# Own adjacency rows loaded once in natural layout and turned on TensorE, with the inside softmax in three parts

### Which function is being tuned?

```python
# layer 0: N = 4096, F = 256
A = (adj != 0).astype(x.dtype)
hidden = x @ W + b
x = layernorm(x + A @ hidden / jnp.sum(A, axis=0)[:, None])
# layer 1: attention; b = edge_encoding = adj, mask = same graph (ptr)
a = jnp.where(mask, (x @ Wq.T + bq) @ (x @ Wk.T + bk).T * scale, 0.0)
scores = (a + adj + adj) * jnp.where(mask, 1.0, -1000000.0)
x = layernorm(x + (jax.nn.softmax(scores, axis=-1) * mask) @ (x @ Wv.T + bv))
```

### What does the change do?

The dense own rows' columns of chunk 1 and the small own rows' blocks are no longer loaded from the transposed matrix. The natural rows are loaded early (the four 1 MB blocks of the small rows, the two of the dense rows, and the dense rows' inside part in one go), turned to 0/1 in bf16 by DVE, and TensorE turns each 128x128 tile by a product with a bf16 identity; ACT copies the result to at or own_at. The host puts the own rows first in chunk 1 rather than chunk 0. Degree blocks of three groups are compared and counted by DVE in one instruction. The small rows' whole softmax, and the natural rows, lie before the end of the products. The inside softmax of the dense rows is taken in three parts (chunks 0 and 1, chunk 2, chunk 3), each shifted by its own maximum and multiplied by the values on its own, and joined by weights at the end.

```diff
-    OWN = (0, 1, DT, DT + 1)
+    OG = 1
+    OT = OG * GT
+    OWN = (OT, OT + 1, DT, DT + 1)
-    PT = 4
+    PT = 2
-    STREAM = chunk("product", 0, range(GROUPS)) + chunk("own", DG, LARGE)
-    STREAM += mixed(chunk("product", 1, range(GROUPS)), degrees_of(0)) + chunk("product", 3, LARGE)
-    STREAM += degrees_of(1) + chunk("product", 2, range(DG + 2)) + degrees_of(2)
-    STREAM += chunk("product", 2, range(DG + 2, GROUPS)) + mixed(chunk("product", 3, SMALL), degrees_of(3))
-    STREAM += chunk("own", DG, SMALL[:2]) + [("natural", i, h) for i, h in NATURAL[:QT]] + chunk("own", DG, SMALL[2:])
-    STREAM += degrees_of(DG) + [("natural", i, h) for i, h in NATURAL[QT:]]
+    STREAM = products(0, 0, 1, 2, 3, 4) + nat[0] + products(0, 5, 6) + nat[1] + products(0, 7)
+    STREAM += products(OG, 0) + deg_[0][0] + products(OG, 1) + deg_[0][1] + products(OG, 2) + deg_[0][2] + products(OG, 3) + nat[2]
+    STREAM += products(OG, 4) + deg_[1][0] + products(OG, 5) + nat[3] + products(OG, 6) + own[0] + products(OG, 7) + own[1] + nat[4]
+    STREAM += products(3, 0) + own[2] + products(3, 1) + nat[5] + products(3, 2) + own[3] + products(3, 3) + own[4] + products(3, 4) + deg_[1][1]
+    STREAM += products(2, 0) + deg_[1][2] + products(2, 1) + deg_[DG][0] + deg_[DG][1] + products(2, 2) + deg_[DG][2] + deg_[2][0]
+    STREAM += products(2, 3) + deg_[2][1] + products(2, 4) + deg_[2][2] + products(2, 5) + deg_[3][0] + products(2, 6) + deg_[3][1]
+    STREAM += products(2, 7) + deg_[3][2] + products(3, 5, 6, 7)
...
-                    if kind == "own" and g > DG:
-                        sp.dma_start(slot[:, :, 0:QW], adj_t[r, g, :, :, 0:QW]).then_inc(raw_loaded[n % RAW], 16)
+                    if kind == "own" or (kind == "product" and r == OG):
+                        tiles = len(counts_degree(g)) if kind == "own" else GT
+                        sp.dma_start(slot[:, 0:tiles, QW:CW], adj_t[r, g, :, 0:tiles, QW:CW]).then_inc(raw_loaded[n % RAW], 16)
...
+                def turn(i, half, t, bank, col):
+                    return nc.tensor.matmul(ps[:, bank, col:col + P], kept[i][half][:, (t % DT) * P:(t % DT + 1) * P], ident_b[:],
+                                            start=True, stop=True)
+                def turn_dense(g):
+                    for e in range(QT):
...
+                        for q in range(GT):
+                            last = turn(e, g // DG, GT * g + q, TURN_BANK[k % TURN], q * P)
+                        last.then_inc(nat_ps, 1)
...
+                    if r == OG and g + 1 < GROUPS:
+                        turn_dense(g + 1)
...
-                for i in range(PT):
-                    transpose_probs(i)
-                for i in range(2 * DG):
-                    weighted_keys(i)
...
-                values(O_BANK, (uT_hi, uT_lo), o_ps)
-                keep_busy(PT_BANK[2], tT_hi[:, 0, 0:P], tT_hi[:, 0, :], 36)
...
+                keys_and_scores(2)
+                transpose_probs(1)
+                weighted_keys(0)
...
+                set_values(0)
+                weighted_keys(4)
+                weighted_keys(5)
...
+                set_values(1)
...
+                weighted_keys(6)
+                weighted_keys(7)
+                set_values(2)
...
+                def take_dense(k, g):
...
+                    for e in range(QT):
+                        act.wait_ge(nat_ps, QT * g + e + 1)
+                        nc.scalar.copy(at[:, k % AT, :, e * P:(e + 1) * P],
+                                       ps[:, TURN_BANK[(QT * g + e) % TURN], :].rearrange("p (q w) -> p q w", w=P)).then_inc(at_own_ready, 1)
...
-                    if n in OWN_DEGREES:
-                        for q in range(QT):
-                            last = ts(item[:, q, :], item[:, q, :], 0.0, None, ALU.not_equal, ALU.add,
+                    if n in FUSED:
+                        for q in counts_degree(g):
+                            last = ts(item[:, q, cols], item[:, q, cols], 0.0, None, ALU.not_equal, ALU.add,
                                       accum_out=degp[:, GT * g + q, r:r + 1])
```

More of the change, by code:

```diff
@@ L77, in gnn_then_graph_attention, with fused_through @@
     LAST = [max(k for k, (r, _) in enumerate(ORDER) if r == c) for c in range(DG)]
-    OWN_DEGREES = [n for n in places("degree") if STREAM[n][2] == DG]
-    COUNTED = [n for n in places("product", "own", "degree") if STREAM[n][2] <= DG and n not in OWN_DEGREES]
+    FUSED = [n for n in places("own", "degree") if STREAM[n][0] == "own" or STREAM[n][2] in (0, 1, DG)]
+    COUNTED = [n for n in places("product", "degree") if STREAM[n][2] <= DG and n not in FUSED]
     DEGREES = [n for n in COUNTED if STREAM[n][0] != "product"]
+    def fused_through(n):
+        return sum(c <= n for c in FUSED)
     def counted_through(n):
@@ L183, in gnn_then_graph_attention @@
         sp_ = sba("sp_", [P, QT, P], F32)
-        attention.close()
+        sba("fill_p", [P, DT * QW - 4 * KT * QW - QT * 2 * F - 2 * QW - QT * P], F32)
+        pT_hi = sba("pT_hi", [P, PT, 2 * QW], F32R)
+        pT_lo = sba("pT_lo", [P, PT, 2 * QW], F32R)
+        res = sba("res", [P, 2 * QT, F], F32)
+        assert 4 * PT * QW + 2 * QT * F == (DT - GT) * F
+        attention.close()
+        suT_hi, suT_lo, fin = sT_hi, sT_lo, res
+        keys = ExitStack()
+        sbk = tensors(keys)
+        kn = [sbk(f"kn{r}", [P, GT, 2 * F], F32R) for r in range(DG - 1)] + [kn_last]
+        keys.close()
         general = ExitStack()
@@ L234, in gnn_then_graph_attention @@
         var_ready = sem("var_ready")
+        ovar_ready = sem("ovar_ready")
+        own_rstd_ready = sem("own_rstd_ready")
         fvar_ready = sem("fvar_ready")
         xt_loaded = [sem(f"xt_loaded{g}") for g in range(GROUPS)]
-        x_loaded = sem("x_loaded")
+        x_loaded = [sem(f"x_loaded{g}") for g in range(DG)]
         b0_loaded = sem("b0_loaded")
@@ L408, in _ @@
             with sp.If(flag == 0):
-                for n, (kind, r, g) in enumerate(STREAM):
+                for n, item in enumerate(STREAM):
+                    kind, r, g = item
                     if n >= RAW:
@@ L530, in keys_low, with block_own @@
                     rows = slice(GT * r, GT * (r + 1))
-                    nc.gpsimd.tensor_tensor(kn[:, rows, F:2 * F], xk[:, rows, :], kn[:, rows, 0:F].bitcast(F32),
+                    nc.gpsimd.tensor_tensor(kn[r][:, :, F:2 * F], xk[:, rows, :], kn[r][:, :, 0:F].bitcast(F32),
                                             ALU.subtract).then_inc(kn_lo_ready, 1)
+                def block_own(u):
+                    for h in range(2):
+                        rows = slice(h * GRAPH, (h + 1) * GRAPH)
+                        other = slice((1 - h) * GRAPH, (2 - h) * GRAPH)
+                        last = nc.gpsimd.memset(sadj[rows, u, other], -OUTSIDE)
+                    last.then_inc(sadj_ready, 1)
                 def mask_own(i):
@@ L648, in _, with turn_small, own_products @@
             with pe.If(flag == 0):
-                def own_products(t, group, start, stop):
+                def turn(i, half, t, bank, col):
[3 more added lines that the diff above has]
+                    for e in range(QT):
+                        k = QT * g + e
+                        pe.wait_ge(*((inside_edges, QT) if g < DG else (nat_ready, QT)))
+                        if k >= TURN:
+                            pe.wait_ge(at_own_ready, k - TURN + 1)
+                        for q in range(GT):
+                            last = turn(e, g // DG, GT * g + q, TURN_BANK[k % TURN], q * P)
+                        last.then_inc(nat_ps, 1)
+                def turn_small(first, count):
+                    for k in range(first, first + count):
+                        half = 2 * k // DT
+                        pe.wait_ge(nat_ready, QT * (2 + half))
+                        if k >= TURN:
+                            pe.wait_ge(own_taken, k - TURN + 1)
+                        else:
+                            pe.wait_ge(at_own_ready, QT * GROUPS - TURN + 1 + k)
+                        for h in range(2):
+                            for u in range(QT):
+                                last = turn(QT + u, half, 2 * k + h, OWN_TURN_BANK[k % TURN], h * QW + u * P)
+                        last.then_inc(own_ps, 1)
+                def own_products(g):
+                    pe.wait_ge(own_taken, 2 * (g + 1))
+                    t = GT * (g % DG)
                     for q in range(GT):
@@ L724, in weighted_keys @@
                 def weighted_keys(i):
+                    part = SET[i // 2]
+                    first, end = SET_PAIRS[part]
                     pe.wait_ge(pT_lo_ready, i + 1)
+                    if i == first:
+                        pe.wait_ge(*((scores, 2), (scores, 5), (held_ready, QT))[part])
                     if i % 2 == 0:
@@ L790, in _ @@
                         pe.wait_ge(sums_free, 2 if r == DG - 1 else 4)
+                    if (r, g) == (0, GROUPS - 1):
```

(167 more changed lines are left out.)

551 lines of the change are left out of this document (309 added, 242 removed).

### What did one profiled run look like?

The page is one execution under the profiler, slowest core; times in us unless marked ns, Lnnn a source line. Parts: engine busy times, 40 slices in busy tenths (PEclk is TensorE's granted clock), DMA queues, the critical chain, the costliest instruction groups (busy, mean ns, idle before and its releaser), DMA issues.

```text
span 265.0 us, 4601 instructions; the slowest of 8 cores (256.5 to 265.0 us)
## 1 busy us (share of the span) xinstructions
PE 232.7 (88%) x1782; PEld 226.9 (86%) x1782; DVE 163.0 (62%) x287; ACT 146.9 (55%) x375; POOL 53.2 (20%) x58
## 2 busy tenths in 40 slices
PE   7399999999999999999399999988793996779980
PEld 7498999999999999999399998988793996679970
DVE  2359797335541671334448896577575965998754
ACT  2347628914996572498876458252621679258410
POOL 1039999100000000000003300003014300660011
PEclk9779999999979999999979999999998899999797
DMA  5999999999999979999999998999699559930001
GB/s 115 287 335 291 272 314 334 333 341 352 314 315 324 339 244 331 315 335 338 346 346 341 319 343 324 331 329 331 247 295 294 184 141 249 333 142 1 2 28 61
DMA packets 14878, 71.67 MB, mean 270 GB/s; under 512 B 1922, under 2 KB 5250, under 8 KB 7810
## 3 DMA queue, kind: packets, MB, share of 16 engines
q1 hardware_dynamic: 14850, 71.31, 82.5%
HBM read 70.78 MB, written 0.52 MB: 269 GB/s over the span
## 4 chain that ended last, share of the span: by engine, by line
PE 39%; DMA 24%; DVE 21%; ACT 9%; POOL 3%; issue 2%; SPq 1%; DVEq 0%; POOLq 0%; ACTq 0%
PE ps L638 19%; DMA raw<-in_adj_t 16%; PE ps L582 10%; ACT counted_edges L962 6%; DMA raw<-in_adj_own 5%; PE ps L654 3%; DVE least L1193 3%; DMA raw<-in_x_t 2%; DVE xk L1210 2%; PE ps L589 2%; DVE at L1132 2%; DVE xk L1230 2%; DVE raw L1181 2%; DVE xT_lo L1124 2%; DVE xstats L1213 2%
## 5 line engine op out<-in xcount | busy, mean ns | idle before, releaser
L638 PE MATMUL ps<-hid,at 128*128 128x256 f32 x1024 | 126.0, 285 | 7.9 <-DVE at L1132 7.7
L638 PEld LDWEIGHTS ps<-hid,at 128*128 128x128 f32 x1024 | 124.7, 194 | 8.9 <-issue 4.7
L1132 DVE TENSOR_SCALAR at<-raw 128x2048 fp32r<-128x2048 f32 x32 | 40.9, 1277 | 41.8 <-DMA raw<-in_adj_t 32.6
L962 ACT ACTIVATE counted_edges<-raw 128x512 uint8<-128x512 f32 x66 | 40.8, 620 | 28.4 <-DVE raw L1181 28.0
L962 ACT ACTIVATE counted_edges<-at 128x512 uint8<-128x512 f32 x72 | 44.6, 621 | 19.9 <-DVE at L1132 19.1
L524 POOL TENSOR_TENSOR rstd<-xmean,consts 128x4 f32<-128x4 f32 (+1 forms) x5 | 3.7, 733 | 161.3 <-DVE xmean L1216 161.3
L487 POOL TENSOR_TENSOR hid<-hsum,hid 128x512 fp32r<-128x512 f32 x16 | 29.6, 1886 | 16.0 <-ACT hid L930 16.0
L1181 DVE TENSOR_SCALAR raw<-raw 128x2048 f32<-128x2048 f32 (+1 forms) x17 | 20.3, 1192 | 12.6 <-DMA raw<-in_adj_t 12.4
L654 PE MATMUL ps<-hid,own_at 128*128 128x256 f32 x128 | 18.8, 313 | 4.2 <-DVE own_at L1176 4.2
L654 PEld LDWEIGHTS ps<-hid,own_at 128*128 128x128 f32 x128 | 18.2, 220 | 4.4 <-DVE own_at L1176 4.4
L582 PE MATMUL ps<-w_hi,xT_hi 128*128 128x256 f32 x64 | 14.5, 310 | 4.8 <-DVE xT_lo L1124 4.7
(11 more groups left out here) (178 smaller groups left out, 304.5 us busy)
## 6 DMA issues: line engine op xcount, KB each, us to landing
raw<-in_adj_t SPq DMA_DIRECT2D x49, 1024.0 KB, 10.4
raw<-in_adj_own SPq DMA_DIRECT2D x6, 1024.0 KB, 12.6
raw<-in_x_t SPq DMA_DIRECT2D x8, 512.0 KB, 10.2
raw<-in_adj_t SPq DMA_DIRECT2D x6, 512.0 KB, 8.7
xk<-in_x SPq DMA_DIRECT2D x4, 512.0 KB, 6.6
sc<-in_adj_own SPq DMA_DIRECT2D x4, 512.0 KB, 9.9
out<-y SPq DMA_DIRECT2D x2, 256.0 KB, 2.7
w_in<-in_W SPq DMA_DIRECT2D x1, 256.0 KB, 3.1
```

What stands on the lines that cost most here:

```text
L638: last = nc.tensor.matmul(ps[:, bank + t // 2, (t % 2) * F:(t % 2 + 1) * F], at[:, k % AT, q, t * P:(t + 1) * P], hid[:, GT * g + q, half ...
L962: last = nc.scalar.activation(counted_edges[:, q, :], edges[:, q, :], ACT.Copy, accum_out=degp[:, GT * g + q, r:r + 1])
L1132: ts(at[:, k % AT], raw[:, n % RAW], 0.0, None, ALU.not_equal).then_inc(at_ready, 1)
```

### How fast was the old version?

| what | value |
|---|---|
| time, median of 3 runs | 271.72 us |
| the profiled execution's span, slowest core (core 2) | 265.0 us (cores 256.5 to 265.0 us) |
| PE busy | 232.7 us (88%) |
| DVE, ACT, POOL busy | 163.0, 146.9, 53.2 us |
| DMA | 71.67 MB, mean 270 GB/s, 82.5% of 16 engines |

### What was expected?

The prediction took PE as the bound: 194.6 + 24.7 - 8 = 211 us to the last product's end, plus 42 makes a 253 us span, plus 6.7 gives 259.7 us; it predicted 259.5 us, range 250 to 268.

### What happened to the run time?

Change in run time: +8.9%.

The changed kernel takes 295.58 us (293.33 to 296.31, four runs) against 271.65 us beside it: ratio 1.089, 95% interval 1.084 to 1.094. It is 24 us slower; 259.5 us, with a range of 250 to 268, was predicted.

What follows compares the result with a forecast made beforehand.

Steps and rivals of the forecast that it cites:

- PE can't give back the 25 us; it becomes the bound: Whole kernel: fewer bytes save 25 us of transfers at 335 GB/s, PE cannot save as much and becomes the limit.
- 8.5 MB fewer: Transfers: halved product loads, smaller own loads and three dropped loads save about 8.5e6 bytes, or 25 us at 335 GB/s.
- 8 of its 8.7 us of idle time: Product stages: about 8 of the 8.7 us PE idled between 120 and 180 us would be filled with work.
- The products' end, 211 us: End of PE's last product: 194.6 us before, plus 24.7 us of added PE work, less 8 us idle, gives 211 us.
- Turns, 12 us: PE: 128 bf16 turns of 128x128 at 0.06 to 0.12 us each, 8 to 15 us, say 12.
- 42 us behind the last product: After the last product: about 29 us of PE work, 7 us closing chain and 6 us waits among DVE, ACT and PE.
- 29 were summed: PE behind the last product: two chunks' scores, eight probability transposes, 96 weighted-key matmuls, four value products, about 29 us.
- The way to a slower kernel that was named: Own-chunk products: in-order ACT and DVE hold PE 2 us at each of eight, tail 47 us: about 277 us; slower 0.09.

### Why was the prediction wrong?

**The main cause.** The adjacency blocks come late to TensorE. The change puts every transfer ahead of the last product, and nearly all pass through four raw buffers, among them the natural blocks (the own rows as they lie), each of which holds its buffer until ACT has taken its exponential. TensorE then waits for blocks and for ACT's copies of turned ones, and its clock falls. With the natural blocks' minimum, mask and exponential left out and their buffers freed after the comparison, the kernel took 281.3 us instead of 294.7; with the twelve degree blocks (of which only sums are wanted) loaded to a quarter and all else as it was, 282.8 instead of 294.1; with both, 269.8 us, where the kernel before takes 270.1. The first 13.4 us are the price of work that the change moved ahead of the last product. The second 11.3 us show that TensorE waits for transfers there, but all of these twelve blocks stood ahead of it before as well. The same two cuts were not made in the kernel before, so that they add up to the 24 us lost does not show that they are all of its cause.

**"PE can't give back the 25 us; it becomes the bound": the step that failed.** The prediction expected TensorE's own work to be the limit once 8.5 MB were saved. It took the bytes as the transfers' only limit, found 8.5 MB fewer, gave PE 8 of its 8.7 us of idle time back in the product stages, and had no term for new waits or for a lower clock. Instead PE stood idle for some 28 us ahead of the last product's end and lost about 14 us more to its clock. Two things were overlooked.

- The bytes that count are those ahead of the last product. Before, the small rows' last four own blocks (2.5 MB in units of 1024 KB), six natural blocks (6), three half degree blocks (1.5), half of the inside part (1) and the late x and bias (0.4) came behind it: 11.4 units or 11.9 MB of the 70.8 MB read, so that 59 MB lay ahead. After, all 62.3 MB read lie ahead. The total fell by 8.5 MB and what the products wait behind rose by 3.4 MB. It could be counted from the list of the order alone. This count is not enough by itself: 3.4 MB at 335 GB/s are 10 us, an estimate, which would put the end of the last product near 205 us (it was 194.5 before); it came at 251.8. The order alone was not put back in any run.
- The transfers' rate also hangs on how soon buffers come free. In this kernel a half-width block landed no sooner after its issue than a full one (10.5 us for 512 KB, 10.4 us for 1024 KB), four are on their way at most, and half-width ones fill a buffer with half the bytes. Behind the landing a natural block kept its buffer for 6 more us (landed 95.7, next issue 101.4). From 100 to 120 us the queue moved 175 GB/s where it had moved 326; with the natural blocks' softmax left out it moved 285. Widening the half-width blocks again, 6.5 MB more, cost 5.7 us, not 20: the bytes saved were mostly not the ones paid for.

**The products' end, 211 us: off by 41 us.** The prediction had TensorE's last product end at 211 us; on the slowest core it came at 251.8 us. PE's own work had been summed well: 36.5 us where the products start, 138 us for 1024 + 128 matmuls at 0.12 us, 8 us of turns and some 27 us of weights, keys, queries and scores make 210 us. Of the 42 us of difference some 28 us are PE idle time between 36.5 and 251.8 us, read from its stretches; the rest, about 14 us by subtraction, is work at a lower clock. Behind a wait of 4.70 us a product took 5.33 us and behind one of 3.96 us it took 6.56 us, against 4.07 us undisturbed; the mean granted clock of the slowest core fell from 0.956 to 0.905, between the levels of 2.4 and 1.2 GHz. The Trainium skill, "TensorE: Matmul & The Clock Gate", section "HAM oscillation — how this bites in real kernels", tells of matmuls that run cold again after each wait for a transfer; the trace agrees, with 0.83 granted in four stretches of 20 us in which PE idled for 4 to 6 us (100 to 140 and 180 to 220 us) and 1.00 in those from 60 to 80 and from 140 to 160 us, without idle time. Here the clock fell behind waits for ACT's copies too.

**Turns, 12 us: too dear.** The prediction put the 128 turns of 128x128 tiles on TensorE at 8 to 15 us, say 12. Eight turns and a product take 4.34 us from start to start where the product alone takes 3.85: 0.06 us each, 8 us for all 128, the low end of the estimate. With the dense rows loaded whole and not turned, the kernel took 296.4 us, about the same as with the turns (294.7).

**42 us behind the last product: right.** 42.6 us were measured, and 42.5 to 42.7 us in the three kernels with either or both of the two cuts. Its largest part fits as well: PE is busy for 30.3 us of it, where 29 were summed. What the softmax in three parts does to this stretch by itself was not tried.

**The way to a slower kernel that was named** (in-order ACT and DVE hold PE by 2 us at each of eight products and a long tail, 277 us) had the right mechanism in part: PE waited 7.8 and 5.6 us for ACT's copies. It lacked that the same order holds the raw buffers, and had the tail too long (47 us); the kernel came out 19 us slower still.

**Small pieces are not the cause.** With the half-width blocks packed so that they move in pieces of 4 KB instead of 1 KB the kernel took 292.3 us, 2.4 us less (3.4 by the ratio). The Trainium skill, "DMA: Bandwidth & Descriptors", section "Specifications", puts the least size for line rate at 512 B; by that 1 KB pieces are large enough, and the run agrees to within those 2.4 to 3.4 us.

**Still open.** With the natural blocks' softmax left out and the degree blocks cut, the products end at 226 us and not at 211, and the time only equals that of before. PE's idle time behind the start is 13.6 us there, in small waits, and its clock is low from 200 us on (0.81); these were read from the trace, not shown by a run. Nor was it shown whether the natural blocks cost time by their buffers, by ACT's order, or by the 26 us of work on DVE and ACT, since all went together.

### What carries over to other kernels?

Before crediting a cut in bytes, cut the order of transfers at the work that ends the stage and count the bytes ahead of it: a smaller total with more ahead can be a loss. Then take the rate from the ring of buffers, bytes in flight over the time from issue to the buffer's release, and ask of each new kind of block who releases it and what else that engine does first. A block whose release hangs on a second and a third engine is a candidate for a buffer of its own, or for a place behind the last block that TensorE waits for; neither was tried here.

### What did the runs show of the hardware that was not expected?

- In this queue a 512 KB block landed after 10.5 us and a 1024 KB block after 10.4 us (medians); packed into fewer pieces the half block took 9.2 us. The time is not fixed for a size: with the degree blocks cut to a quarter the 512 KB blocks landed after 7.6 us, and with the half-width blocks widened the 1024 KB ones after 11.4 us.
- A bf16 128x128 turn between products costs 0.06 us (eight turns add 0.49 us), against 0.12 us for an f32 one (16 in 1.91 us in the kernel before).
- Two cuts in transfers, one of holding time and one of bytes, added up within the runs' spread: 13.4 and 11.3 us alone, 24.3 us together.
- Which core is slowest changes from run to run: in one execution of the changed kernel the cores ended between 277.4 and 294.4 us, 17 us apart, where those of before lay between 256.5 and 265.0 us. The core that ended first there, at 277.4 us, was the last in another execution, at 294.5 us.
